# Cluster attention in a two-layer block: one VectorE operation writes the block matrix of the output products, where four ScalarE copies wrote it

## The chip, the core and the metric

The kernel runs on one NeuronCore of a Trainium2 chip. The metric is the device time of one execution in microseconds; the time before is the median of three runs. The engines are named as the profile names them: PE is TensorE (PEld its weight loads), DVE is VectorE, ACT is ScalarE, POOL is GpSimd, and SP is the queue that issues most DMAs.

## What is computed

Two layers are applied to an image batch `x` of shape (2, 96, 256, 256), each as `x = x + layer(group_norm(x))`. Layer 0 is windowed attention with a depthwise convolution; the change does not touch it. Layer 1 is cluster attention, cut here to what matters:

```
v = Wv x + bv ;  f = Wf x + bf            # 256 features = 8 heads of 32, 256 x 256 pixels
# fold: 64 blocks of 32 x 32 points per image; everything below is per block and head
centers, value_centers = 2x2 max pools of f and v          # 4 centres
sim  = sigmoid(beta + alpha * cos(centers, points))
mask = one_hot(argmax over the centres) ; sim = sim * mask
agg  = (sum over points of v * sim + value_centers) / (count of points + 1)
out  = sum over centres of agg * sim      # back to the points
out  = Wp out + bp
```

## The kernel before

Layer 0 runs first, in stages of its own. Layer 1 is `stage_cluster`, the last stage. It works through 128 blocks of 32x32 points (64 per image), one after another, two per turn of the hardware loop; each engine has its own instruction list, and semaphores tie them together. In each step of the loop three blocks are in work, and the order in which an engine takes them up is the order of the code in `step`.

Per step TensorE does the following. The eight projections of the next block (`unit`, L1504) are spread over the step as filler, into two halves of `ps_p`. Between them stand the small products of the current block and of the one behind it. For the block behind it the chain is: `agg` summed over the points with the masked similarities (L1570, L1575), folded over the four quarters of the points by a product with `stack` (L1583 for the sums, L1584 for the counts), copied to `aggt`, multiplied by the value weights (L1590), made into numerators `num` by VectorE (L1804, L1809), and multiplied by the output weights `wpt` (L1597). The product at L1597 is a 32x96 matrix in `ps_s`: 32 rows are 8 heads by 4 centres, 96 columns the output channels. It still has to be divided by the counts: VectorE makes the reciprocal `rc` (L1798, L1800).

The last products of a block (L1606) spread this matrix over the points: `simc` holds the similarities with its 128 rows as four quarters of the points by 32 rows. One product takes two quarters' rows at once, 64 of them, and so needs a matrix `gbd` in which the rows of the other quarter are zero. `gbd` is therefore 128 x 2 x 96: rows of quarter q hold the 32x96 matrix in half q % 2, and zeros in the other half. Before, the zeros are written once by a memset ahead of the loop, and for each block ScalarE makes four copies from `ps_s` with the scale `rc`, one into each quarter (L1685). TensorE waits for them at L1606. VectorE then adds the products to the image rows in `xs` (L1825), which SP writes out every eight blocks.

On VectorE the order at this place is: `num` (L1804, L1809), the reduction of projection 6 (L1712, `pool_max`), two operations on the cosines of the current block (L1814, L1817), the reduction of projection 7, and the two additions at L1825.

Of the kernel before, what the change touches and what calls it, by code (L numbers as in the profile page):

```python
# [57 lines left out]
def constants():  # L58

    ident = np.eye(P, dtype=np.float32)  # L60
    groups = np.zeros((C, C), np.float32)
    for g in range(0, C, GROUP):
        groups[g:g + GROUP, g:g + GROUP] = 1.0 / GROUP
    centre = (np.eye(C) - np.full((C, C), 1.0 / C)).astype(np.float32)
    mean = np.full((C, C), 1.0 / C, np.float32)
    part, halves = np.arange(P), P // B // (C // GROUP)
    pairs = (part[:, None] // halves == part[None] // halves).astype(np.float32) / halves
    fold = (part[:, None] % (P // B) // halves == np.arange(C)[None] // GROUP).astype(np.float32) / halves
    batch = (part[:, None] // (P // B) == np.arange(B)[None]).astype(np.float32)
    sel = np.zeros((P, C), np.float32)  # L70
    sel[::32] = 1.0
    channel, feature = np.arange(P), np.arange(HD)
    same = (channel[:, None] // D1 == channel[None] // D1).astype(np.float32)
    headc = (feature[:, None] // D1 == np.arange(H1 * NC1)[None] // NC1).astype(np.float32)
    headc = np.ascontiguousarray(headc.reshape(HD // P, P, -1).transpose(1, 0, 2))
    first = np.broadcast_to(np.arange(NC1, 0, -1, dtype=np.float32), (P, 64, NC1)).copy()
    return dict(c_sel=sel, c_stack=np.tile(np.eye(32, dtype=np.float32), (P // 32, 1)), c_pairs=pairs, c_fold=fold, c_batch=batch, c_same=same, c_headc=headc, c_first=first, c_ident=ident, c_groups=groups, c_centre=centre, c_mean=mean)

# [1287 lines left out]
def stage_cluster(nc, e):  # L1366
# [24 lines left out]
    with ExitStack() as ctx:  # L1391
        def sb(name, shape, dt=F32):
            return ctx.enter_context(nc.sbuf_tensor(f"cl_{name}", shape, dt))
# [18 lines left out]
        onesb = sb("onesb", [P, 1], BF16)  # L1412
        stack = sb("stack", [P, HM])

# [17 lines left out]
        agg = sb("agg", [P, K1 + 1])  # L1432
        cnt, rc = sb("cnt", [HM, 1]), sb("rc", [HM, 1])
        aggt = sb("aggt", [K1, HM + 1])
        num = sb("num", [P, F, HM])
# [16 lines left out]
        def _(sp):  # L1452
# [4 lines left out]
                     (wpo[:], a["L1_conv_Wp"]), (bp[:], column(a["L1_conv_bp"])),  # L1457
                     (same[:], a["c_same"]), (headc[:], a["c_headc"]), (stack[:], a["c_stack"]), (first[:], a["c_first"]),
                     (alpha[:], a["L1_conv_sim_alpha"].rearrange("(o n) -> o n", o=1).to_broadcast([P, 1])),
# [26 lines left out]
        def _(pe):  # L1486
            pe.wait_ge(w_in, 14 * 16)
            for w in (wfc, wvc):
# [4 lines left out]
            mm.then_inc(prep_mm, 1)  # L1493
            pe.wait_ge(prep, 7)
            for b in range(B):
# [19 lines left out]
                def step(t, m, has):  # L1515
# [64 lines left out]
                    if Ck:  # L1580
                        after(pe, S["agg_sb"], 1, i - 1, 1)
                        pe.nop().then_inc(e.passed, 1)
                        nc.tensor.matmul(ps_s[0:K1, 0:HM], agg[:, 0:K1], stack[:], start=True, stop=True)  # L1583
                        nc.tensor.matmul(ps_s[0:HM, HM:HM + 1], stack[:], agg[:, K1:K1 + 1], start=True, stop=True).then_inc(S["at_mm"], 1)  # L1584
                    if A:
                        unit(i + 1, n, 5)
                    if Ck:
                        after(pe, S["at_sb"], 1, i - 1, 1)
                        for f in range(F):
                            mm = nc.tensor.matmul(ps_s[:, f * HM:(f + 1) * HM], wvt[:, f * P:(f + 1) * P], aggt[:, 0:HM], start=True, stop=True)  # L1590
                        mm.then_inc(S["av_mm"], 1)
# [21 lines left out]
        def _(act):  # L1613
            act.preload_act_table_set("natural_log_exp_and_others")
            act.wait_ge(prep, 7)
            for b in range(B):
# [18 lines left out]
                def step(t, m, has):  # L1635
# [38 lines left out]
                    if Ck:  # L1674
                        after(act, S["at_mm"], 1, i - 1, 1)
                        nc.scalar.copy(aggt[:], ps_s[0:K1, 0:HM + 1]).then_inc(S["at_sb"], 1)
                    if has(t + 2):
                        after(act, S["gt_mm"], 2, i, 2)
                        stage(t + 2, i + 2, m)
                    if Ck:  # L1680
                        after(act, S["gg_mm"], 1, i - 1, 1)
                        after(act, S["rc_sb"], 1, i - 1, 1)
                        after(act, S["o_mm"], 2, i - 1)
                        for q in range(Q):
                            last = nc.scalar.activation(gbd[q * HM:(q + 1) * HM, q % 2, :], ps_s[0:HM, 0:C], ACT.Copy, scale=rc[:])  # L1685
                        last.then_inc(S["gbd_sb"], 1)
                pipeline(act, NB, U, 2, 1, step)

        @block.vector
        def _(dve):  # L1690
            for x in (g[C:K1], ):
                nc.vector.memset(x, 1.0).then_inc(prep, 1)
            nc.vector.memset(onesb[:], 1.0).then_inc(prep, 1)
            nc.vector.memset(gbd[:], 0.0).then_inc(prep, 1)
            nc.vector.memset(lnsc[:], float(0.5 * np.log(SC))).then_inc(prep, 1)
            dve.wait_ge(w_in, 14 * 16)
            dve.wait_ge(prep_mm, 1)
            nc.vector.tensor_copy(wft[:].rearrange("k (f c) -> k f c", f=F), ps_gt[0:K1, 0:2, :]).then_inc(prep, 1)
            nc.vector.tensor_copy(wvt[:].rearrange("k (f c) -> k f c", f=F), ps_gt[0:K1, 2:4, :]).then_inc(prep, 1)
            nc.vector.tensor_copy(wpt[:].rearrange("c f k -> c (f k)"), ps_s[:, 0:F * C]).then_inc(prep, 1)  # L1700
            dve.wait_ge(prep, 7)
            for b in range(B):
# [13 lines left out]
                def step(t, m, has):  # L1716
# [183 lines left out]
```

## Time and profile before

| | us |
|---|---|
| median of 3 runs | 9203.42 (9200.89 to 9213.81) |
| the profiled execution's own time | 9193.74 |
| its span, first to last instruction | 9192.2 |
| TensorE busy in the span | 7978.2 (87%) |
| VectorE busy | 6005.1 (65%) |
| ScalarE busy | 5144.7 (56%) |
| mean granted TensorE clock | 0.945 of 2.4 GHz |

The profile is one execution. Its page gives busy times over all stages; the trace answers narrower questions. A timeline row reads: start, length, engine, line, operation, what it writes <- what it reads, shapes, count of instructions in the group, and in brackets how long the engine was idle before it and what ended that. A row marked x16 is one group of 16 instructions; matmuls of 32-bit data appear as two instructions each. The ends of matmuls are modelled, so that a group may seem to begin a little before the one ahead has ended. A row of windows reads: the stretch and its length, busy time and count of PE, PEld, DVE, ACT and POOL, PEclk, DMA share, GB/s; PEclk is the granted TensorE clock, 1.00 for 2.4 GHz and 0.50 for 1.2 GHz.

### The profile page before, as it was taken

To read this page: it belongs to the slowest core of one execution; us is meant where nothing else is said; L and a number is where in the kernel's file an instruction comes from. 1 tells how busy PE (TensorE), PEld (TensorE's weight loads), DVE (VectorE), ACT (ScalarE), POOL (GpSimd) and SP (SyncE) were. 2 spreads that over 40 slices of the span, in tenths; PEclk is the share of its full clock that TensorE was granted. 3 is DMA by queue.
4 is the path that set the end of the run, shared out by engine and by line. 5 is a ranking of instruction groups with operands and counts; after the bars stand their busy time and mean duration, and the time that the engine had idled before them with its cause. 6 is when DMAs were issued, how large, how long until landed. Compare 5 with 4: busy or idle time off the path is not lost. (4 is left out here: it accounts for less than half of the span.)

```text
span 9192.2 us, 166994 instructions
## 1 busy us (share of the span) xinstructions
PE 7978.2 (87%) x47797; PEld 3852.4 (42%) x47797; DVE 6005.1 (65%) x11949; ACT 5144.7 (56%) x8164; POOL 2023.5 (22%) x2821
## 2 busy tenths in 40 slices
PE   2988999999999999996989989997777999879988
PEld 0324555555555555553222235542223444434443
DVE  6346777777777777775444456664446777767776
ACT  2985777777777777775766632222113444434444
POOL 0003444444444444443332212220000000000000
PEclk9998999999999999998998889998888999989998
DMA  7663343333333333332998899999992121021220
GB/s 268 202 189 99 108 121 117 107 107 119 121 106 108 115 120 111 107 107 76 272 284 266 267 259 310 308 301 285 284 284 65 44 55 47 22 64 32 55 55 28
DMA packets 1122543, 1376.87 MB, mean 150 GB/s; under 512 B 122482, under 2 KB 930482, under 8 KB 1103666
## 3 DMA queue, kind: packets, MB, share of 16 engines
q1 hardware_dynamic: 855280, 1149.86, 42.1%
q0 software_dynamic: 30672, 110.12, 4.5%
q10 hardware_dynamic: 236530, 116.22, 4.2%
q8 instruction: 21, 0.34, 0.0%
q14 instruction: 40, 0.33, 0.0%
HBM read 605.65 MB, written 483.26 MB: 118 GB/s over the span
## 5 line engine op out<-in xcount | busy, mean ns | idle before, releaser
L658 DVE TENSOR_REDUCE at_mx<-at_psS 128x2 f32<-128x512 f32 x2888 | 1891.8, 686 | 110.9 <-PE at_psS L483 40.1
L581 ACT ACTIVATE at_pr<-at_psT 128x1024 f32<-128x1024 f32 x1444 | 1440.7, 1026 | 461.5 <-PE at_psT L493 461.5
L483 PE MATMUL at_psS<-at_ks,at_qs 96*128 96x256 bf16 x5776 | 1002.0, 275 | 47.7 <-DVE at_mx L658 3.2
L493 PE MATMUL at_psT<-at_qs,at_ks 98*128 98x256 bf16 x5776 | 874.9, 273 | 38.8 <-DMA at_qs<-at_nmt 38.1
L1203 PE MATMUL cv_ps<-cv_hin,cv_band 128*128 128x390 f32 x2304 | 773.9, 495 | 79.4 <-POOL cv_band L1191 69.4
L505 PE MATMUL at_psO<-at_pr,at_vs 128*32 128x256 f32 x11552 | 773.6, 385 | 2.1 <-ACT at_pr L581 2.1
L1241 DVE TENSOR_TENSOR cv_z<-cv_d,cv_hin 64x1152 f32<-64x1152 f32 x384 | 548.7, 1429 | 294.8 <-ACT cv_d L1220 288.8
L483 PEld LDWEIGHTS at_psS<-at_ks,at_qs 96*128 96x128 bf16 x5776 | 481.2, 98 | 553.8 <-DVE at_mx L658 431.1
L1326 PE MATMUL ct_ps<-ct_zin,ct_w 96*96 96x512 f32 x1024 | 551.9, 701 | 163.5 <-DVE ct_out L1355 135.5
L493 PEld LDWEIGHTS at_psT<-at_qs,at_ks 98*128 98x128 bf16 x5776 | 530.1, 97 | 259.2 <-issue 197.4
L1504 PE MATMUL cl_ps_p<-cl_g,cl_wvt 97*128 97x512 f32 x1024 | 621.8, 693 | 0.3 <-DVE cl_vc L1712 0.2
L1504 PE MATMUL cl_ps_p<-cl_g,cl_wft 97*128 97x512 f32 x1024 | 579.4, 649 | 46.7 <-ACT cl_g L1623 45.1
L1203 PEld LDWEIGHTS cv_ps<-cv_hin,cv_band 128*128 128x128 f32 x2304 | 430.4, 190 | 423.9 <-issue 59.1
L1629 ACT ACTIVATE cl_fsq<-cl_ps_p 128x512 f32<-128x512 f32 x512 | 304.4, 594 | 484.8 <-PE cl_ps_p L1504 484.1
L1220 ACT ACTIVATE cv_d<-cv_ps,cv_bias 128x1170 f32<-128x1170 f32 x192 | 237.5, 1237 | 594.4 <-PE cv_ps L1203 588.7
L1712 DVE TENSOR_REDUCE cl_vc<-cl_ps_p 128x2 f32<-128x512 f32 x512 | 354.1, 692 | 315.3 <-PE cl_ps_p L1504 315.1
L1108 DVE SCALAR_TENSOR_TENSOR ex_yt<-ex_tin,shift,ex_pr 96x512 f32<-96x512 f32 x256 | 263.9, 1108 | 440.7 <-PE ex_pr L1015 440.7
L566 PE MATMUL at_psM<-at_rcp,at_wp 128*96 128x512 f32 x722 | 398.6, 634 | 164.7 <-DVE at_rcp L689 164.7
L505 PEld LDWEIGHTS at_psO<-at_pr,at_vs 128*32 128x32 f32 x11552 | 301.5, 109 | 486.3 <-ACT at_pr L581 284.5
L1338 ACT ACTIVATE ct_uin<-ct_uin,ct_shift 96x1024 f32<-96x1024 f32 x128 | 140.1, 1141 | 566.3 <-DMA ct_uin<-summed 566.3
L974 POOL TENSOR_TENSOR ex_ut<-ex_xin,ex_tin 96x2048 f32<-96x2048 f32 x64 | 289.3, 4520 | 699.9 <-DVE ex_tin L1100 699.9
L746 POOL TENSOR_TENSOR at_parts<-at_rest,at_parts 128x512 f32 (+1 forms) x361 | 418.2, 1158 | 65.3 <-POOL at_parts L744 62.3
(217 smaller groups left out, 13530.1 us busy)
## 6 DMA issues: line engine op xcount, KB each, us to landing
at_qs<-at_parts SPq DMA_DIRECT2D x2166, 64.0 KB, 2.5
at_ks<-at_parts SPq DMA_DIRECT2D x2166, 64.0 KB, 2.5
cv_hin<-hidden SPq DMA_DIRECT2D x192, 594.0 KB, 5.4
hidden_sum<-cv_z ACTq DMA_DIRECT2D x192, 576.0 KB, 6.8
ct_zin<-hidden_sum SPq DMA_DIRECT2D x126, 768.0 KB, 16.8
hidden<-ex_hida SPq DMA_DIRECT2D x72, 1056.0 KB, 5.8
at_ys<-y_normed POOLq DMA_DIRECT2D x152, 384.0 KB, 5.4
stats_xin<-x SPq DMA_DIRECT2D x24, 2048.0 KB, 7.2
```

Of the source, the lines that this page charges most:

```text
L483: mm = nc.tensor.matmul(psS[:, u % 2, (h % 2) * TOK:(h % 2 + 1) * TOK], qs[0:KQ, m, h, b * TOK + nt * P:b * TOK + nt * P + P], ks[0:KQ, m, ...
L493: mm = nc.tensor.matmul(psT[:, u % 2, h % 2, kt * TOK:(kt + 1) * TOK], ks[0:KM, m, h, b * TOK + kt * P:b * TOK + kt * P + P], qs[0:KM, m, ...
L505: mm = nc.tensor.matmul(psO[h * VW:(h + 1) * VW, b * TOK:(b + 1) * TOK], vs[:, m, b * 2 + kt, h * VW:(h + 1) * VW], pr[:, 2 * b + h // 2, ...
L566: nc.tensor.matmul(psM[0:C, :], wp[:], rcp[:], start=True, stop=True).then_inc(p_mm, 1)
L581: nc.scalar.activation(pr[:, u].rearrange("p h k n -> p h (k n)"), psT[:, u % 2, :, :], ACT.Exp).then_inc(t_exp, 1)
L658: nc.vector.tensor_reduce(mx[:, 2 * hp:2 * hp + 2, b * 2 + nt], psS[:, u % 2, :].rearrange("p (h k) -> p h k", h=2), AX.X, ALU.max).then_i ...
L746: nc.gpsimd.tensor_tensor(part[:, 2, :], rest[:], part[:, 1, :], ALU.subtract).then_inc(qk_lo, 1)
L1203: mm = nc.tensor.matmul(ps[:, m % 2, j, 0:JN * NO].rearrange("p (k b o) -> p (k b) o", k=JN, b=B), band[:, m, sh].rearrange("p s r -> p (s ...
L1241: nc.vector.tensor_tensor(z[rows, m].rearrange("p k b w -> p (k b) w"), d[rows, m % 2].rearrange("p j (q o) -> p (j q) o", o=WB + 1)[:, :, ...
L1326: mm = nc.tensor.matmul(ps[:, s, :], w2[:, k, :], zin[:, m, k, :, s, :], start=(k == 0), stop=(k == G - 1))
L1504: nc.tensor.matmul(ps_p[:, u % 2, :], w[:, f * P:(f + 1) * P], g[:, m, h * T:(h + 1) * T], start=True, stop=True).then_inc(S["p_mm"], 1)
L1712: nc.vector.tensor_reduce(dst[:, m, f, 2 * h:2 * h + 2], ps_p[:, u % 2, :].rearrange("p (r k c) -> p k r c", k=2, c=BS // 2), AX.XY, ALU.m ...
```

## The change

The four copies on ScalarE go, and so does the memset of `gbd`. Instead the product with the output weights is made four times, once into each of the four column groups of TensorE, so that `ps_s` holds the same 32x96 matrix in all 128 rows. One VectorE operation, behind the reduction of projection 6, multiplies it by `rc` and by a constant `odd` (128x2, 1 where the quarter of the row has the parity of the half, else 0), and writes all of `gbd`. For that `rc`, and the counts it is made from, must stand in all 128 rows: `stack` grows from 128x32 to 128x128 columns, so that L1584 writes the counts to 128 rows, and `aggt`, `cnt` and `rc` have 128 rows. One more constant is loaded at the start.

```diff
-    c_stack=np.tile(np.eye(32, dtype=np.float32), (P // 32, 1))
+    c_stack=np.tile(np.eye(32, dtype=np.float32), (P // 32, P // 32)), c_odd=odd
+    odd = (np.arange(P)[:, None] // 32 % 2 == np.arange(2)[None]).astype(np.float32)
...
     # TensorE
-    nc.tensor.matmul(ps_s[0:K1, 0:HM], agg[:, 0:K1], stack[:], start=True, stop=True)
-    nc.tensor.matmul(ps_s[0:HM, HM:HM + 1], stack[:], agg[:, K1:K1 + 1], start=True, stop=True).then_inc(S["at_mm"], 1)
+    nc.tensor.matmul(ps_s[0:K1, 0:HM], agg[:, 0:K1], stack[:, 0:HM], start=True, stop=True)
+    nc.tensor.matmul(ps_s[:, HM:HM + 1], stack[:], agg[:, K1:K1 + 1], start=True, stop=True).then_inc(S["at_mm"], 1)
...
     for f in range(F):
-        mm = nc.tensor.matmul(ps_s[0:HM, 0:C], num[:, f, :], wpt[:, f, :], start=(f == 0), stop=(f == F - 1))
+        for q in range(Q):
+            mm = nc.tensor.matmul(ps_s[q * HM:(q + 1) * HM, 0:C], num[:, f, :], wpt[:, f, :],
+                                  start=(f == 0), stop=(f == F - 1), skip_group_check=True)
     mm.then_inc(S["gg_mm"], 1)
...
     # ScalarE
-    nc.scalar.copy(aggt[:], ps_s[0:K1, 0:HM + 1]).then_inc(S["at_sb"], 1)
+    nc.scalar.copy(aggt[:], ps_s[:, 0:HM + 1]).then_inc(S["at_sb"], 1)
...
-    if Ck:
-        after(act, S["gg_mm"], 1, i - 1, 1)
-        after(act, S["rc_sb"], 1, i - 1, 1)
-        after(act, S["o_mm"], 2, i - 1)
-        for q in range(Q):
-            last = nc.scalar.activation(gbd[q * HM:(q + 1) * HM, q % 2, :], ps_s[0:HM, 0:C], ACT.Copy, scale=rc[:])
-        last.then_inc(S["gbd_sb"], 1)
...
     # VectorE
-    nc.vector.memset(gbd[:], 0.0).then_inc(prep, 1)
...
     if A:
         pool_max(i + 1, n, 6)
+    if Ck:
+        after(dve, S["gg_mm"], 1, i - 1, 1)
+        after(dve, S["rc_sb"], 1, i - 1, 1)
+        after(dve, S["o_mm"], 2, i - 1)
+        nc.vector.scalar_tensor_tensor(out=gbd[:], in0=ps_s[:, 0:C].unsqueeze(1).to_broadcast([P, 2, C]), scalar=rc[:],
+                                       in1=odd[:].unsqueeze(2).to_broadcast([P, 2, C]),
+                                       op0=ALU.mult, op1=ALU.mult).then_inc(S["gbd_sb"], 1)
```

VectorE's list in the loop at this place, before (the names are those of the tiles with the stage's prefix; REGISTER_ALU and ISA rows are bookkeeping of the loop; the line numbers are the kernel before's):

```order
L1809 TENSOR_TENSOR cl_num<-cl_num,cl_headc 128x64 [waits cl_nums]
L93 REGISTER_ALU
L1712 TENSOR_REDUCE cl_vc<-cl_ps_p 128x2 [waits cl_p_mm]
L1814 TENSOR_SCALAR cl_cos<-cl_cos,cl_alpha,cl_beta 128x256 [waits cl_cos_sb]
L93 ISA
L1817 TENSOR_SCALAR cl_z<-cl_cos 128x256 [waits cl_zs]
```

The same place on VectorE in the changed kernel:

```order
L1804 TENSOR_TENSOR cl_num<-cl_num,cl_headc 128x64 [waits cl_nums]
L94 REGISTER_ALU
L1707 TENSOR_REDUCE cl_vc<-cl_ps_p 128x2 [waits cl_p_mm]
L1811 SCALAR_TENSOR_TENSOR cl_gbd<-cl_ps_s,cl_rc,cl_odd 128x192 [waits cl_o_mm,cl_rc_sb,cl_gg_mm]
L1816 TENSOR_SCALAR cl_cos<-cl_cos,cl_alpha,cl_beta 128x256 [waits cl_cos_sb]
L94 ISA
L1819 TENSOR_SCALAR cl_z<-cl_cos 128x256 [waits cl_zs]
```

The operation on `gbd` now stands between the reduction of projection 6 and the two operations on the cosines, and waits for TensorE there.

TensorE's list in the loop from L1583 to the products with `gbd`, before:

```order
L1583 MATMUL cl_ps_s<-cl_stack,cl_agg 97x32 [waits cl_agg_sb]
L1584 MATMUL cl_ps_s<-cl_agg,cl_stack 32x1
L93 REGISTER_ALU
L1504 MATMUL cl_ps_p<-cl_g,cl_wvt 128x512 [waits cl_pooled]
L1590 MATMUL cl_ps_s<-cl_aggt,cl_wvt 128x32 [waits cl_at_sb]
...
L1597 MATMUL cl_ps_s<-cl_wpt,cl_num 32x96 [waits cl_nums]
L1597 MATMUL cl_ps_s<-cl_wpt,cl_num 32x96
L93 REGISTER_ALU
L1504 MATMUL cl_ps_p<-cl_g,cl_wvt 128x512 [waits cl_pooled]
L1606 MATMUL cl_ps_o<-cl_simc,cl_gbd 96x256 [waits cl_o_done,cl_sc_sb,cl_gbd_sb]
```

The same stretch on TensorE in the changed kernel:

```order
L1584 MATMUL cl_ps_s<-cl_stack,cl_agg 97x32 [waits cl_agg_sb]
L1585 MATMUL cl_ps_s<-cl_agg,cl_stack 128x1
L94 REGISTER_ALU
L1505 MATMUL cl_ps_p<-cl_g,cl_wvt 128x512 [waits cl_pooled]
L1591 MATMUL cl_ps_s<-cl_aggt,cl_wvt 128x32 [waits cl_at_sb]
...
L1599 MATMUL cl_ps_s<-cl_wpt,cl_num 32x96 [waits cl_nums]
L1599 MATMUL cl_ps_s<-cl_wpt,cl_num 32x96 x7
L94 REGISTER_ALU
L1505 MATMUL cl_ps_p<-cl_g,cl_wvt 128x512 [waits cl_pooled]
L1609 MATMUL cl_ps_o<-cl_simc,cl_gbd 96x256 [waits cl_o_done,cl_sc_sb,cl_gbd_sb]
```

Nothing changes its place on TensorE: the count product has 128 output rows instead of 32, and the product with `wpt` is there eight times instead of twice.

## Rows read from the trace of the kernel before

**Rows 1.** Windows of the cluster stage, one per image: length, busy us (count) per engine.

```profile
6986.51:8053.68 1067.17, 964.08 (x6363) 459.47 (x6363) 779.12 (x2244) 502.85 (x1243) 0.00 (x0) 0.93 0.14 38
...
8125.94:9169.57 1043.63, 937.32 (x6363) 451.14 (x6363) 776.89 (x2244) 500.65 (x1243) 0.00 (x0) 0.96 0.15 39
```

**Rows 2.** Timeline of TensorE in one block at full clock.

```profile
8196.15 0.52 PE L1597 MATMUL cl_ps_s<-cl_wpt,cl_num 128*32 128x96 f32 x4 [0.15 <-DVE cl_num L1809]
...
8196.59 1.13 PE L1504 MATMUL cl_ps_p<-cl_g,cl_wvt 97*128 97x512 f32 x2
...
8198.20 1.11 PE L1606 MATMUL cl_ps_o<-cl_simc,cl_gbd 64*96 64x256 f32 x8 [0.48 <-ACT cl_gbd L1685]
...
8201.90 1.12 PE L1504 MATMUL cl_ps_p<-cl_g,cl_wft 97*128 97x512 f32 x2
...
8202.96 1.07 PE L1542 MATMUL cl_ps_dn<-cl_fsq,cl_headc 128*32 128x256 f32 x16
...
8206.97 0.54 PE L1570 MATMUL cl_ps_s<-cl_gt,cl_simm 128*32 128x97 f32 x16
...
8209.41 0.33 PE L1583 MATMUL cl_ps_s<-cl_stack,cl_agg 128*97 128x32 f32 x2 [0.82 <-ACT cl_agg L1673]
...
8209.82 1.12 PE L1504 MATMUL cl_ps_p<-cl_g,cl_wvt 97*128 97x512 f32 x2
...
8210.78 0.53 PE L1590 MATMUL cl_ps_s<-cl_aggt,cl_wvt 97*128 97x32 f32 x4
...
8211.15 1.10 PE L1504 MATMUL cl_ps_p<-cl_g,cl_wvt 97*128 97x512 f32 x2
```

**Rows 3.** The same timeline, VectorE and ScalarE, from the end of that block.

```profile
8196.03 0.69 DVE L1712 TENSOR_REDUCE cl_vc<-cl_ps_p 128x2 f32<-128x512 f32 x1
...
8196.64 0.41 DVE L1814 TENSOR_SCALAR cl_cos<-cl_cos,cl_alpha,cl_beta 128x256 f32<-128x256 f32 x1
8196.78 1.36 ACT L1685 ACTIVATE cl_gbd<-cl_ps_s,cl_rc 32x96 f32<-32x96 f32 x4 [1.41 <-PE cl_ps_s L1597]
...
8197.76 0.69 DVE L1712 TENSOR_REDUCE cl_vc<-cl_ps_p 128x2 f32<-128x512 f32 x1 [0.39 <-PE cl_ps_p L1504]
...
8199.77 1.41 DVE L1825 SCALAR_TENSOR_TENSOR cl_xs<-cl_ps_o,cl_bp,cl_xs 96x512 f32 x2 [1.32 <-PE cl_ps_o L1606]
```

**Rows 4.** Instructions of L1685: who waited for it (us, times), whole run.

```profile
PE cl_ps_o L1606: 47.0, 98
```

**Rows 5.** Timeline of a block with a stretch at half clock, TensorE and ScalarE.

```profile
7156.78 0.33 PE L1583 MATMUL cl_ps_s<-cl_stack,cl_agg 128*97 128x32 f32 x2 [0.82 <-ACT cl_agg L1673]
...
7160.84 2.08 PE L1504 MATMUL cl_ps_p<-cl_g,cl_wvt 97*128 97x512 f32 x2
7161.03 1.37 ACT L1685 ACTIVATE cl_gbd<-cl_ps_s,cl_rc 32x96 f32<-32x96 f32 x4 [2.03 <-PE cl_ps_s L1597]
...
7162.85 2.02 PE L1606 MATMUL cl_ps_o<-cl_simc,cl_gbd 64*96 64x256 f32 x8
```

**Rows 6.** Windows from one L1583 to the next, windows of clock falls, and a long stretch.

```profile
8209.41:8225.56 16.15, 14.51 (x102) 7.02 (x103) 12.47 (x37) 8.11 (x20) 0.00 (x0) 1.00 0.00 0
...
7156.78:7175.43 18.65, 17.63 (x102) 8.00 (x102) 12.48 (x37) 8.18 (x20) 0.00 (x0) 0.82 0.00 0
7175.43:7191.78 16.35, 14.59 (x103) 7.11 (x103) 12.61 (x38) 8.07 (x20) 0.00 (x0) 1.00 0.00 0
...
7159.00:7165.80 6.80, 6.80 (x17) 2.47 (x16) 3.12 (x11) 1.33 (x5) 0.00 (x0) 0.50 0.00 0
...
7210.20:7217.00 6.80, 6.80 (x17) 2.47 (x16) 3.02 (x11) 1.44 (x5) 0.00 (x0) 0.50 0.00 0
...
8621.00:8971.00 350.00, 313.49 (x2218) 151.70 (x2216) 269.30 (x779) 174.97 (x434) 0.00 (x0) 1.00 0.21 54
```

**Rows 7.** VectorE's instructions of the stage by line: mean ns of one.

```profile
L1740 DVE SCALAR_TENSOR_TENSOR cl_nwt<-cl_nwt,cl_rcn 128x8 f32<-128x8 f32 x126 | 21.0, 167 | 4.4
```

**Rows 8.** SP's queue at the start of the stage: start, length of the issue.

```profile
6932.31 0.42 SPq L1462 DMA_DIRECT2D cl_first<-c_first  x1
```

More of the change, by code:

```diff
@@ L76, in constants @@
     first = np.broadcast_to(np.arange(NC1, 0, -1, dtype=np.float32), (P, 64, NC1)).copy()
-    return dict(c_sel=sel, c_stack=np.tile(np.eye(32, dtype=np.float32), (P // 32, 1)), c_pairs=pairs, c_fold=fold, c_batch=batch, c_same=same, c_headc=headc, c_first=first, c_ident=ident, c_groups=groups, c_centre=centre, c_mean=mean)
+    return dict(c_sel=sel, c_stack=np.tile(np.eye(32, dtype=np.float32), (P // 32, P // 32)), c_odd=odd, c_pairs=pairs, c_fold=fold, c_batch=batch, c_same=same, c_headc=headc, c_first=first, c_ident=ident, c_groups=groups, c_centre=centre, c_mean=mean)
 class Env:
@@ L1412, in stage_cluster @@
         onesb = sb("onesb", [P, 1], BF16)
-        stack = sb("stack", [P, HM])
+        stack, odd = sb("stack", [P, P]), sb("odd", [P, 2])
         xs = sb("xs", [C, 2, BS, W])
@@ L1432, in stage_cluster @@
         agg = sb("agg", [P, K1 + 1])
-        cnt, rc = sb("cnt", [HM, 1]), sb("rc", [HM, 1])
-        aggt = sb("aggt", [K1, HM + 1])
+        cnt, rc = sb("cnt", [P, 1]), sb("rc", [P, 1])
+        aggt = sb("aggt", [P, HM + 1])
         num = sb("num", [P, F, HM])
@@ L1457, in _ @@
                      (wpo[:], a["L1_conv_Wp"]), (bp[:], column(a["L1_conv_bp"])),
-                     (same[:], a["c_same"]), (headc[:], a["c_headc"]), (stack[:], a["c_stack"]), (first[:], a["c_first"]),
+                     (same[:], a["c_same"]), (headc[:], a["c_headc"]), (stack[:], a["c_stack"]), (odd[:], a["c_odd"]), (first[:], a["c_first"]),
                      (alpha[:], a["L1_conv_sim_alpha"].rearrange("(o n) -> o n", o=1).to_broadcast([P, 1])),
@@ L1486, in _ @@
         def _(pe):
-            pe.wait_ge(w_in, 14 * 16)
+            pe.wait_ge(w_in, 15 * 16)
             for w in (wfc, wvc):
@@ L1493, in _ @@
             mm.then_inc(prep_mm, 1)
-            pe.wait_ge(prep, 7)
+            pe.wait_ge(prep, 6)
             for b in range(B):
@@ L1589, in step @@
                         for f in range(F):
-                            mm = nc.tensor.matmul(ps_s[:, f * HM:(f + 1) * HM], wvt[:, f * P:(f + 1) * P], aggt[:, 0:HM], start=True, stop=True)
+                            mm = nc.tensor.matmul(ps_s[:, f * HM:(f + 1) * HM], wvt[:, f * P:(f + 1) * P], aggt[0:K1, 0:HM], start=True, stop=True)
                         mm.then_inc(S["av_mm"], 1)
@@ L1614, in _ @@
             act.preload_act_table_set("natural_log_exp_and_others")
-            act.wait_ge(prep, 7)
+            act.wait_ge(prep, 6)
             for b in range(B):
@@ L1693, in _ @@
             nc.vector.memset(onesb[:], 1.0).then_inc(prep, 1)
-            nc.vector.memset(gbd[:], 0.0).then_inc(prep, 1)
             nc.vector.memset(lnsc[:], float(0.5 * np.log(SC))).then_inc(prep, 1)
-            dve.wait_ge(w_in, 14 * 16)
+            dve.wait_ge(w_in, 15 * 16)
             dve.wait_ge(prep_mm, 1)
@@ L1700, in _ @@
             nc.vector.tensor_copy(wpt[:].rearrange("c f k -> c (f k)"), ps_s[:, 0:F * C]).then_inc(prep, 1)
-            dve.wait_ge(prep, 7)
+            dve.wait_ge(prep, 6)
             for b in range(B):
@@ L1797, in step @@
                         after(dve, S["at_sb"], 1, i - 1, 1)
-                        nc.vector.tensor_scalar(cnt[:], aggt[0:HM, HM:HM + 1], 1.0, None, ALU.add).then_inc(S["cnt_sb"], 1)
+                        nc.vector.tensor_scalar(cnt[:], aggt[:, HM:HM + 1], 1.0, None, ALU.add).then_inc(S["cnt_sb"], 1)
                         after(dve, S["cnt_sb"], 1, i - 1, 1)
```

## The prediction

> **What bounds the kernel now.** I read the page first; its busy shares are means over all stages, and the change touches the last one alone. The window table of that stage [rows 1] shows its two halves, one per image: TensorE is busy 90% of each, VectorE 73 to 74%, ScalarE 47 to 48%. So TensorE is the bound, and what counts is the time in which it waits or runs at half its clock.
>
> The timeline of one block at full clock shows where it waits [rows 2]: after the products at L1597 and the last projection (L1504 at 8196.59) it sits idle for 0.48 us until the four copies at L1685 are done, and only then starts L1606. ScalarE begins those copies at 8196.78 and needs 1.36 us for the four [rows 3]. Over the run L1606 waits 98 times for L1685, 47.0 us in all [rows 4]: 0.48 us on average, so the block shown is typical. In 30 of the 128 blocks there is no such wait.
>
> Those 30 are the blocks in which the clock falls. In the one shown [rows 5] the last projection takes 2.08 us instead of 1.13, the copies end at 7161.03 + 1.37 = 7162.40, and L1606 starts at 7162.85 because only then is the projection through. The windows [rows 6] give the price: a granted clock of 0.50 (1.2 GHz) from 7159.0 to 7165.8, a block of 18.65 us against 16.15 to 16.35 at 1.00 (2.4 GHz); I take 16.25, so a half-clock block costs 2.4 us more. The next fall shown comes at 7210.2, 51.2 us later, and a stretch of 350 us in the second image has none at all.
>
> **The change part by part.**
> *The wait.* Where nothing holds TensorE, it begins a group about 0.06 us before the modelled end of the group ahead: L1542 starts at 8202.96, and the projection ahead of it ends at 8201.90 + 1.12 = 8203.02 [rows 2]. So L1606 could start at 8197.72 - 0.06 = 8197.66 instead of 8198.20: 0.54 us a block. Over the run: 47.0 + 98 x 0.06 = 53 us.
>
> *Is the new operation done by then?* It starts when the products end. Sixteen small matmuls in four column groups are in the trace already: L1570 has the same output shape but one column more, and its 16 take 0.54 us where the four of L1597 take 0.52 [rows 2]. So they end at 8196.15 + 0.54 = 8196.69. VectorE is then just through with its reduction (8196.03 + 0.69 = 8196.72) [rows 3]. ScalarE started 0.11 us after the products' end, so I put VectorE at 8196.80. The operation's shape, 128x192 with two tensor inputs and a scalar per partition, is not in the trace. Bounds: 0.17 us for the same operation on 128x8 [rows 7] and 0.71 us for it on 96x512 (two in 1.41 us) [rows 3]. On a line between them 192 elements take 0.17 + 184/504 x 0.54 = 0.37 us; L1814, 256 elements in 0.41 us, is near. So it is ready at 8197.17, 0.49 us before TensorE wants it; with the upper bound, at 8197.51, still before. Its price is hidden behind the last projection whatever the value.
>
> The Trainium skill speaks against this part. "TensorE: Matmul & The Clock Gate", Part 3 (The mechanism), says that a weight load overlaps running matmuls only when its row group differs, and four column groups share their rows. By it the 12 added loads would be exposed and the products end later. Here the trace differs: L1570 also loads all its weights into column groups on the same rows and has 16 loads and matmuls done in 0.54 us. What the rule would cost is the third rival below.
>
> *What queues behind the new wait on VectorE.* L1814 and the operation behind it start 0.5 us later, which pushes the last reduction from 8197.76 to about 8197.9; it ends at 8198.6. Its customers are the second projection of the next block and, through the queue, L1825, which now starts at 8199.77 [rows 3] and would start at 8199.23. So 0.6 us of slack is left. ScalarE loses 1.36 us a block that nothing waited for except L1606.
>
> *The wider matmul at L1584.* Its weights grow from 32 to 128 columns. Now L1583 and L1584 together take 8209.41 to 8209.82, 0.41 us for four instructions; the four of L1590, all with 128 columns, take 8210.78 to 8211.15, 0.37 us [rows 2]. So it could save 0.04 us; with both loads fully exposed at the L1590 pace (0.09 each) it could cost 0.18. I take nothing, by L1590, which has the shape. Its copy on ScalarE has 33 columns as before, and the counts on VectorE still one element a partition: nothing.
>
> *Setup.* One more load is issued ahead of the first image rows; an issue there takes 0.42 us [rows 8], and the first rows are what ScalarE waits for: 0.5 us once. The memset that goes is off that path.
>
> *The clock.* In a half-clock block there is no wait to take away, so those blocks stay at 18.65 us while the others shrink to 15.71; each block more or fewer at half clock is now worth 2.94 us. How many there will be is the largest unknown. The fall shown sets in at 7159.0, 2.2 us after L1583 at 7156.78 [rows 5], behind the wait for agg (0.82 us) and the thin products that follow. The change leaves that place alone, so I expect falls to go on there. But they do not come in every block, and other block lengths put them elsewhere. Where they come 51.2 us apart it is one block in three (18.65 + 2 x 16.25), which over the whole stage would be 42; there were 30. I take a third of the way, 34: +4 x 2.94 = 12 us. The ends are none and one block in two (63).
>
> *Sum.* -53 + 12 + 0.5 = -40.5 us, against the profiled execution's own 9193.74 us: 9153. That execution lies 9.7 us below the median of the runs shown, which is what three or four half-clock blocks are worth; with the same distance the median comes to **9163 us**.
>
> **The rivals.**
> *The falls thin out.* Less idle time per block could leave TensorE too busy to be throttled. For it: the stretch of 350 us without a fall [rows 6] shows that blocks of this make-up can run at full clock for long. Against it: the wait removed is not the one ahead of the fall. With 10 falls left: -53 - 20 x 2.94 = -112, a median of 9092; with 20, 9122; with none, 9063. The Trainium skill has a rule that leads here ("TensorE: Matmul & The Clock Gate", Part 1, What's actually happening): the default state is throttled, and activity releases it.
>
> *The falls come more often*, the rival on the other side. Shorter blocks meet the throttle in every second block instead of every third: its place is the stretch that begins behind L1583 and ends in the next block's first projections, its price 2.94 us a block, and it decides at 30 + 53/2.94 = 48 half-clock blocks, where the gain is used up. With 52 the median is 9216, with 63 it is 9248. For it: in the regular stretches three blocks with one fall take 51.2 us, and two blocks of 15.71 and 18.65 repeat just as well. Against it: nothing that TensorE does ahead of the fall gets thinner.
>
> *The 16 products run one after another.* The four at L1597 reach the next projection after 0.44 us (8196.15 to 8196.59) [rows 2]; sixteen would take 1.76, 1.32 more, less the 0.54 gained: +0.78 x 128 = +100 us, a median of 9303. L1570 and L1542 speak against it.
>
> *The wait goes but something else holds the block*, for instance L1825 or the reductions behind VectorE's new operation: about 9203, no change. Against it: 0.6 us of slack there, and VectorE idle 1.32 us before L1825 [rows 3].
>
> **How the numbers follow.** Forecast with 28 to 41 falls (9145 to 9184): 0.57. Falls thin out: 0.18. Falls more often: 0.15, half of it up to 52 falls. Sixteen in a row: 0.04. Another holder: 0.06. A difference of 0.2%, 18 us, is about what can be told from no change, so faster means below 9185: 0.57 less 0.03 at its upper edge, plus 0.18, 0.72. Within: 0.03, 0.07 of the second rival and 0.06 of the last, 0.16. Slower: 0.08 and 0.04, 0.12. The range takes the forecast, half of the thinning, half of the other clock case and the last case, about 0.8: 9090 to 9215.
>
> **What would show it.** Right: in the new profile L1606 has hardly any wait for the gbd tile, the operation takes 0.3 to 0.45 us, a full-clock block 15.6 to 15.8 us, the products at L1597 still about 0.54, and the last reduction waits for TensorE as before. Wrong: a full-clock block above 16 us (another holder, or the products in a row), or a count of half-clock blocks far from 34, which moves the time by 2.94 us each and can undo or triple the gain.

## The result

The changed kernel takes 9163.45 us (median of 9 runs, 9138.81 to 9178.70), the kernel before 9200.14 us in the same session (9187.07 to 9223.59): a ratio of 0.9957, 95% interval 0.9942 to 0.9971. It is faster by 0.43%, about as much as forecast. A second session gave 9147.12 against 9173.69 us, 0.9972 with the interval 0.9955 to 0.9988. One term of the prediction, the number of blocks in which the clock falls, was too small: 4 more were forecast, and 8 and 13 more were found. The runs below show that the falls take back some 45 of the 68 us that the change saves where there are none: 30 us for the added falls, and 14 us, which the prediction had counted, because blocks with a fall had no wait to lose.

The profiled execution of the changed kernel took 9138.81 us. The head of its page:

```profile
span 9137.3 us, 169622 instructions
...
PE 7959.0 (87%) x49333; PEld 3858.2 (42%) x49333; DVE 6052.3 (66%) x12076; ACT 4970.0 (54%) x7652; POOL 2022.5 (22%) x2821
```

VectorE gained 47 us, ScalarE lost 175, and TensorE got 1536 instructions more (12 a block). The windows of the two images, which answer to [rows 1] (length, busy time and count of PE, PEld, DVE, ACT, POOL, then PEclk, DMA share, GB/s):

```profile
6963.80:8029.00 1065.20, 964.94 (x7150) 465.89 (x7150) 805.08 (x2315) 416.63 (x992) 0.00 (x0) 0.92 0.16 43
...
8098.00:9115.20 1017.20, 935.86 (x6976) 451.72 (x6975) 787.42 (x2262) 408.93 (x973) 0.00 (x0) 0.93 0.15 40
```

The clock is what stands out: 0.92 and 0.93 where it was 0.93 and 0.96.

One block at full clock, TensorE and VectorE, which answers to [rows 2] and [rows 3]:

```profile
8131.40 0.54 PE L1599 MATMUL cl_ps_s<-cl_wpt,cl_num 128*32 128x96 f32 x16 [0.18 <-DVE cl_num L1804]
8131.87 1.12 PE L1505 MATMUL cl_ps_p<-cl_g,cl_wvt 97*128 97x512 f32 x2
8132.01 0.42 DVE L1811 SCALAR_TENSOR_TENSOR cl_gbd<-cl_ps_s,cl_rc,cl_odd 128x192 f32<-128x192 f32 x1
8132.34 0.40 DVE L1816 TENSOR_SCALAR cl_cos<-cl_cos,cl_alpha,cl_beta 128x256 f32<-128x256 f32 x1
...
8132.93 1.11 PE L1609 MATMUL cl_ps_o<-cl_simc,cl_gbd 64*96 64x256 f32 x8
8133.03 0.69 DVE L1707 TENSOR_REDUCE cl_vc<-cl_ps_p 128x2 f32<-128x512 f32 x1
...
8134.45 1.40 DVE L1827 SCALAR_TENSOR_TENSOR cl_xs<-cl_ps_o,cl_bp,cl_xs 96x512 f32 x2 [0.72 <-PE cl_ps_o L1609]
...
8144.11 0.33 PE L1584 MATMUL cl_ps_s<-cl_stack,cl_agg 128*97 128x32 f32 x2 [0.82 <-ACT cl_agg L1676]
8144.27 0.36 PE L1585 MATMUL cl_ps_s<-cl_agg,cl_stack 128*128 128x1 f32 x2
8144.49 1.10 PE L1505 MATMUL cl_ps_p<-cl_g,cl_wvt 97*128 97x512 f32 x2
```

The new operation starts 0.07 us behind the end of the products (8131.94) and is through at 8132.43; TensorE comes to L1609 at 8132.93 with no idle time in brackets. TensorE's waits over the stage (waited for, us in all, times, longest), beside [rows 4]:

```profile
PE cl_ps_s L1584 <- ACT cl_agg L1676: 104.2, 128, 0.8
...
PE cl_ps_o L1609 <- DVE cl_gbd L1811: 2.2, 4, 0.5
```

So the wait of 47.0 us is gone. The wait for agg stands as before. Windows from one L1584 to the next, beside [rows 6]:

```profile
7058.08:7076.69 18.61, 17.52 (x114) 8.20 (x115) 13.09 (x38) 6.77 (x16) 0.00 (x0) 0.82 0.00 0
...
7092.40:7111.01 18.61, 17.52 (x114) 8.07 (x115) 13.03 (x38) 6.77 (x16) 0.00 (x0) 0.82 0.76 178
7111.01:7126.72 15.71, 14.45 (x115) 7.07 (x115) 12.80 (x38) 6.74 (x16) 0.00 (x0) 1.00 0.16 33
7126.72:7145.32 18.60, 17.52 (x114) 8.06 (x115) 13.03 (x38) 6.88 (x16) 0.00 (x0) 0.82 0.00 0
7145.32:7161.03 15.71, 14.45 (x115) 7.06 (x115) 12.81 (x38) 6.74 (x16) 0.00 (x0) 1.00 0.00 0
7161.03:7176.73 15.70, 14.44 (x114) 7.06 (x115) 12.80 (x38) 6.74 (x16) 0.00 (x0) 1.00 0.00 1
7176.73:7192.45 15.72, 14.45 (x115) 7.08 (x115) 12.82 (x38) 6.74 (x16) 0.00 (x0) 1.00 0.00 0
7192.45:7208.16 15.71, 14.44 (x114) 7.06 (x115) 12.81 (x38) 6.74 (x16) 0.00 (x0) 1.00 0.00 0
7208.16:7226.76 18.60, 17.52 (x114) 8.21 (x115) 13.11 (x38) 6.76 (x16) 0.00 (x0) 0.82 0.46 146
```

A block at 1.00 takes 15.71 us where it took 16.15 to 16.35; one with a fall takes 18.61 where it took 18.65. A fall is a stretch of 6.83 us at half the clock (1.2 GHz). Falls now come mostly in groups of three or four, in every second block, and four or so undisturbed blocks follow. Three falls by themselves:

```profile
7060.38:7067.21 6.83, 6.83 (x30) 2.76 (x29) 3.73 (x11) 0.00 (x0) 0.00 (x0) 0.50 0.00 0
...
7094.52:7101.35 6.83, 6.83 (x29) 2.50 (x28) 3.53 (x12) 0.15 (x1) 0.00 (x0) 0.50 0.39 91
7128.65:7135.48 6.83, 6.83 (x29) 2.53 (x29) 3.35 (x12) 0.33 (x1) 0.00 (x0) 0.50 0.00 0
```

They are 34.1 us apart; before, the regular ones were 51.2 us apart.

**Where the time went.** The stage, from the first product at L1583 (after: L1584) in the first block to the same product in the last, took 2183.1 us before and 2151.4 after, 31.7 less. Its blocks, taken as in the windows above: 92 at 1.00 and 30 with a fall before, 84 and 38 after. Five blocks at the ends of the two images are left out of these counts: the clock is low there for 38 to 68 us at a stretch, in every version. The two profiled executions differ by 54.9 us; 22.7 us of the rest lie ahead of the stage, in code that is the same in both but for the stage's setup (one more load, one memset less): the first L1583 stands at 6986.5 us, the first L1584 at 6963.8. That start moves by itself: in the fourteen traces of this study it lies between 6960.1 and 7006.5. Stages, blocks and waits are therefore compared by the traces below, and whole times only with their intervals.

### The profile page after: what moved, and what is told of

It reads as the page before. It is cut to its first block and busy times, and to the rows that moved or that the text cites. A ratio compares the mean times of both kernels' runs of the same rounds, so it can differ in the third digit from the quotient of the medians.

```text
span 9137.3 us, 169622 instructions
## 1 busy us (share of the span) xinstructions
PE 7959.0 (87%) x49333; PEld 3858.2 (42%) x49333; DVE 6052.3 (66%) x12076; ACT 4970.0 (54%) x7652; POOL 2022.5 (22%) x2821
```

## The experiments

All ratios stand against the kernel before in the same session on the same chip. The sessions differ (the median of the kernel before was 9173.69 to 9200.14 us), so rows of different sessions compare by ratios, not by times. "Half" is the number of blocks with a fall, in the one profiled execution.

| version | time, us | ratio (95%) | full-clock block, us | half | wait for gbd, us x times |
|---|---|---|---|---|---|
| before, first and second trace | 9200.14 | 1 | 16.23, 16.25 | 30, 29 | 47.0 x98, 47.2 x99 |
| after, first and second trace | 9163.45 | 0.9957 (0.9942 to 0.9971) | 15.71, 15.71 | 38, 42 | 2.2 x4 |
| e1 products only | 9175.67 | 0.9994 (0.9970 to 1.0017) | 16.25 | 26 | 52.1 x102 |
| e2 two ScalarE operations | 9156.24 | 0.9960 (0.9931 to 0.9988) | 15.98 | 23 | 2.8 x4 |
| e9 the same, scales later | 9169.67 | 0.9973 (0.9956 to 0.9991) | 15.71 | 41 | 2.8 x4 |
| e3 operation twice | 9168.44 | 0.9978 (0.9954 to 1.0002) | 15.70 | 39 | 3.5 x4 |
| e4 operation four times | 9151.98 | 0.9972 (0.9949 to 0.9994) | 16.23 | 15 | 56.3 x113 |
| e5 operation behind the cosines | 9138.19 | 0.9958 (0.9942 to 0.9974) | 15.77 | 34 | 2.2 x4 |
| e6 after, a needless product | 9026.16 | 0.9847 (0.9814 to 0.9880) | 15.71 | 0 | 2.2 x4 |
| e10 before, the same product | 9115.87 | 0.9913 (0.9882 to 0.9943) | 16.23 | 0 | 59.6 x128 |
| e7 after, agg copied first | 8903.20 | 0.9688 (0.9649 to 0.9726) | 14.68 | 0 | 2.2 x4 |
| e8 before, agg copied first | 8976.86 | 0.9774 (0.9743 to 0.9805) | 15.20 | 0 | 59.6 x128 |

Where the wait for `gbd` is on TensorE's path, its count is 128 less the blocks with a fall: 98, 99, 102 and 113 times beside 30, 29, 26 and 15.

**Theory:** the gain is the wait for the four copies, and nothing else in the change costs or saves time on TensorE; what the clock's falls do is a separate matter. **Rivals:** the sixteen products or the wider counts cost TensorE time that the wait hides; VectorE's longer list costs something; the falls follow from the change itself.

### The two halves of the change apart

e1 keeps the products in four column groups and the counts in 128 rows, and makes `gbd` by four ScalarE copies again.

```diff
-    (VectorE) nc.vector.scalar_tensor_tensor(out=gbd[:], ...)
+    (ScalarE) for q in range(Q):
+        last = nc.scalar.activation(gbd[q * HM:(q + 1) * HM, q % 2, :], ps_s[q * HM:(q + 1) * HM, 0:C], ACT.Copy, scale=rc[q * HM:(q + 1) * HM])
```

> The TensorE half of the change alone: the 16 products in four column groups and the counts in 128 rows are there, but gbd is still written by four ScalarE copies, each now from the rows of its own quarter. My theory (the gain is the wait for the copies, TensorE's new work costs nothing): a full-clock block of 16.2 to 16.3 us as before, the products 0.54 us, L1606's wait for the copies about 0.48 us as before, the time within 15 us of the kernel before. Rival, the 16 products or the wider count product cost TensorE time: a full-clock block of 16.4 us or more. Rival, the gain comes from the new products themselves: 15.7 us without VectorE's operation.

The ratio is 0.9994 and includes 1. The block stays at 16.25 us and the wait is back; its timeline:

```profile
7247.59 0.54 PE L1599 MATMUL cl_ps_s<-cl_wpt,cl_num 128*32 128x96 f32 x16 [0.18 <-DVE cl_num L1812]
...
7248.19 1.37 ACT L1688 ACTIVATE cl_gbd<-cl_ps_s,cl_rc 32x96 f32<-32x96 f32 x4 [1.32 <-PE cl_ps_s L1599]
...
7249.61 1.11 PE L1609 MATMUL cl_ps_o<-cl_simc,cl_gbd 64*96 64x256 f32 x8 [0.43 <-ACT cl_gbd L1688]
```

So the TensorE half of the change is free; the rival that it costs something falls.

e2 keeps that half too and lets ScalarE make `gbd` in two operations on all 128 rows, with scales `rco` = rc x odd that VectorE makes.

```diff
+    (VectorE, behind rc) nc.vector.tensor_scalar(rco[:], odd[:], rc[:], None, ALU.mult)
+    (ScalarE) for h in range(2):
+        last = nc.scalar.activation(gbd[:, h, :], ps_s[:, 0:C], ACT.Copy, scale=rco[:, h:h + 1])
```

> The changed kernel with gbd written on ScalarE after all, by two operations over all 128 rows with scales rc*odd that VectorE makes ahead (128x2). My theory (what counts is only that gbd is ready before the last projection ends, 0.49 us after VectorE's operation ends now): two operations of about 0.33 us end some 0.26 us later than VectorE's one of 0.42, still in time: a full-clock block of 15.7 us, no wait for gbd, the time within 25 us of the changed kernel (half-clock blocks differ in number). Rival, moving the work off ScalarE is what gains: a full-clock block near 16.2 us.

The wait is gone as expected, but a block takes 15.98 us, not 15.7. The timeline shows why:

```profile
7214.67 0.23 DVE L1805 TENSOR_SCALAR cl_rco<-cl_odd,cl_rc 128x2 f32<-128x2 f32 x1
7214.81 0.28 DVE L1809 TENSOR_TENSOR cl_num<-cl_ps_s,cl_vcb 128x32 f32<-128x32 f32 x2
...
7215.40 0.54 PE L1599 MATMUL cl_ps_s<-cl_wpt,cl_num 128*32 128x96 f32 x16 [0.45 <-DVE cl_num L1814]
```

`rco` stands ahead of `num` on VectorE, and TensorE waits 0.45 us for `num` instead of 0.18: just the 0.27 us a block. e9 moves `rco` behind `num` and changes nothing else.

> The two ScalarE operations again (scales rc x odd), but the scales are made behind num instead of ahead of it. Theory: the 0.27 us a block that the two-operation version lost was VectorE's scale operation standing ahead of num, which made the products with wpt start later; with it behind num a full-clock block is 15.70 to 15.75 us and L1609 has no wait for gbd. Rival: the two ScalarE operations themselves cost it (their end, or what ScalarE does later): the block stays at 15.95 to 16.0 us. The time depends on the count of half-clock blocks, 2.9 us each: 9140 to 9175 by the theory with 30 to 40 of them.

```profile
7224.66 0.22 DVE L1814 TENSOR_SCALAR cl_rco<-cl_odd,cl_rc 128x2 f32<-128x2 f32 x1
7224.79 0.54 PE L1599 MATMUL cl_ps_s<-cl_wpt,cl_num 128*32 128x96 f32 x16 [0.18 <-DVE cl_num L1811]
...
7225.40 0.57 ACT L1688 ACTIVATE cl_gbd<-cl_ps_s,cl_rco 128x96 f32<-128x96 f32 x2 [1.32 <-PE cl_ps_s L1599]
```

The idle time ahead of the products is 0.18 us again and the block 15.71 us. So one operation on VectorE and two on ScalarE do equally well, as long as no operation is put ahead of `num`; four on ScalarE, from the same 128 rows, bring the wait back (e1). What the product in 128 rows gives is that `gbd` can be written in so few operations.

### How much cover the operation has

e3 puts one needless copy of the operation ahead of it, e4 three.

```diff
+    for x in extra:        # one tile in e3, three in e4
+        nc.vector.scalar_tensor_tensor(out=x[:], ...)     # as for gbd
     nc.vector.scalar_tensor_tensor(out=gbd[:], ...)
```

> The changed kernel with VectorE's operation made twice, first into a tile nobody reads. My theory (0.49 us of cover behind the last projection): ready about 0.35 to 0.42 us later, still in time: a full-clock block of 15.7 to 15.75 us, no wait for gbd. Rival, VectorE's operation is on the path: about 0.4 us more, 16.1 us.

> The changed kernel with VectorE's operation made four times, three of them into tiles nobody reads. My theory: 1.05 to 1.25 us later, less the cover of 0.49: a wait for gbd of 0.5 to 0.75 us and a full-clock block of 16.3 to 16.5 us, a half-clock block hardly longer; the time 40 to 80 us above the changed kernel. Rival, VectorE's time at this place doesn't matter (the shorter chain comes from elsewhere): 15.7 us. Rival, VectorE itself is the bound: 1.2 us more in every block, 16.9 us.

Twice costs nothing: 15.70 us a block, no wait. Four times brings the wait back:

```profile
7202.82 1.07 DVE L1813 SCALAR_TENSOR_TENSOR cl_extra<-cl_ps_s,cl_rc,cl_odd 128x192 f32<-128x192 f32 x3
7203.81 0.41 DVE L1816 SCALAR_TENSOR_TENSOR cl_gbd<-cl_ps_s,cl_rc,cl_odd 128x192 f32<-128x192 f32 x1
7204.27 1.11 PE L1610 MATMUL cl_ps_o<-cl_simc,cl_gbd 64*96 64x256 f32 x8 [0.46 <-DVE cl_gbd L1816]
```

Its block is the kernel before's, 16.23 us, a little below the bounds expected. But the time is not above that of the changed kernel: the ratios overlap, and the stage took 2145.7 us, against 2151.4 and 2163.1. It had 15 falls, half as many as the kernel before, for a reason that no run shows. That was the first sign that the falls are worth as much as the wait.

e5 puts the operation behind the two cosine operations (0.40 + 0.29 us).

```diff
+    nc.vector.tensor_scalar(cos...), nc.vector.tensor_scalar(z...)
     nc.vector.scalar_tensor_tensor(out=gbd[:], ...)
-    nc.vector.tensor_scalar(cos...), nc.vector.tensor_scalar(z...)
```

> The changed kernel with VectorE's operation moved behind the two operations on the cosines (L1816, L1819). My theory: it starts about 0.65 to 0.7 us later, less the cover of 0.49: a wait for gbd of about 0.2 us, a full-clock block of 15.85 to 15.95 us. Rival, the place on VectorE doesn't matter: 15.7 us.

This missed: the block is 15.77 us and there is no wait.

```profile
7250.39 0.54 PE L1599 MATMUL cl_ps_s<-cl_wpt,cl_num 128*32 128x96 f32 x16 [0.18 <-DVE cl_num L1804]
7250.85 0.40 DVE L1809 TENSOR_SCALAR cl_cos<-cl_cos,cl_alpha,cl_beta 128x256 f32<-128x256 f32 x1
...
7251.49 0.41 DVE L1817 SCALAR_TENSOR_TENSOR cl_gbd<-cl_ps_s,cl_rc,cl_odd 128x192 f32<-128x192 f32 x1
7251.96 1.11 PE L1609 MATMUL cl_ps_o<-cl_simc,cl_gbd 64*96 64x256 f32 x8
```

The operation starts 1.10 us behind the start of the products, where in the changed kernel it is 0.61. The cosines push it back by 0.49 us, not by their 0.69, mainly since the first one does not wait for the products: it starts at 7250.85, 0.08 us ahead of their end. The operation on `gbd` ends at 7251.90, 0.06 us ahead of L1609: the 0.49 us use up the cover, and the block is 0.06 us longer.

### The falls of the clock

e6 puts a needless product (97x128x256, result unused) into TensorE's wait for agg, in the changed kernel; e10 does the same in the kernel before.

```diff
+    after(pe, S["pooled"], UN, i + 1, 4)
+    nc.tensor.matmul(ps_p[:, 1, 0:256], wvt[:, 0:P], g[:, n, 0:256], start=True, stop=True)
     after(pe, S["agg_sb"], 1, i - 1, 1)
```

> The changed kernel with one product added on TensorE that nobody needs (97x128 by 256 columns, about 0.43 us), put into the wait of 0.82 us for agg ahead of L1584, into a half of ps_p that the next projection overwrites. My theory (the clock falls belong to the thin stretch around L1584): no block gets longer, 15.7 us, and the falls at that place end: the 38 half-clock blocks go, some 110 us less, about 9050. Rival, the falls go by the length of the blocks or by another place: as many half-clock blocks, about 9163. Rival, the added product costs TensorE its time: 0.4 us a block more.

> The kernel before with the needless product (97x128x256, result unused) in TensorE's wait for agg. Theory: falls of the clock belong to the stretch behind that wait, so here too all blocks run at 1.00; a block stays at 16.23 us, with the wait for the copies at about 0.48 us in all 128 of them, and the time is that of the changed kernel with the same product plus 0.53 us x 128 = 68 us, some 1.5% below the kernel before less 68: 9085 to 9105. Rival (the wait for the copies causes falls of its own): some half-clock blocks are left, each 2.4 us, and the time is 9110 or more with 10 of them.

In neither is a single fall left in the blocks (the low stretches at the ends of the images stay). In e6 the place looks like this:

```profile
7073.94 0.59 PE L1584 MATMUL cl_ps_p<-cl_g,cl_wvt 97*128 97x256 f32 x2
7074.92 0.33 PE L1587 MATMUL cl_ps_s<-cl_stack,cl_agg 128*97 128x32 f32 x2 [0.39 <-ACT cl_agg L1679]
...
7216.37:7232.09 15.72, 14.88 (x116) 7.44 (x117) 12.82 (x38) 6.73 (x16) 0.00 (x0) 1.00 0.74 179
```

TensorE still waits 0.39 us there, the block is as long as before (15.71 us), and the stage is done in 2040.1 us, 117 us less than the mean of the two traces of the changed kernel (2157.3). In the kernel before, the stage goes from 2181.0 (mean of two traces) to 2108.4 us, 72.6 less. The falls alone account for that: 40 falls (mean of 38 and 42) at 18.61 - 15.71 = 2.90 us are 116 us, and 29.5 (mean of 30 and 29) at 18.65 - 16.23 = 2.42 are 71. A needless product of 0.59 us in each block, which takes 0.43 us of idle time away and gives nothing to the result, brought the kernel before 0.9%. TensorE does not idle less in the block of e10 than in the changed kernel's:

```profile
7216.11:7232.46 16.35, 15.03 (x104) 7.41 (x105) 12.52 (x37) 8.14 (x20) 0.00 (x0) 1.00 0.00 0
7232.46:7248.65 16.19, 14.98 (x105) 7.42 (x105) 12.45 (x37) 8.06 (x20) 0.00 (x0) 1.00 0.47 150
```

16.35 - 15.03 = 1.32 us and 16.19 - 14.98 = 1.21 us are idle here, without a fall; in the changed kernel 15.71 - 14.45 = 1.26 us, with 38 and 42. So it is not the sum of the idle time that decides. What remains is the place of the wait or its length: the longest wait in a block of e10 is the one for `gbd`, 0.43 us in the mean (23.9 us in 55 blocks of the first image), and no fall follows it; the wait for agg that the falls follow is 0.82 us. No run parts place from length.

The whole time of e10, 9115.87 us, came out above its range of 9085 to 9105, and above the 9110 at which I had put a rest of falls; there were none, and its stage differs from e6's by 68.3 us where 68 was expected. The rest of the gap between the two lies ahead of the stage, which started at 6988.1 us in e10 and at 6964.9 in e6, and in the two sessions.

With no falls, then, the change is worth what the waits say: 2108.4 - 2040.1 = 68.3 us, 0.53 us a block.

e7 removes the wait for agg itself: ScalarE copies agg ahead of the two operations on `rn`, not behind them. e8 is the same move in the kernel before.

```diff
+    nc.scalar.copy(agg[:], ps_s[:, 0:K1 + 1]).then_inc(S["agg_sb"], 1)
     nc.scalar.activation(rn[:], rn[:], ACT.Ln, scale=SC)
     nc.scalar.activation(rn[:], rn[:], ACT.Exp, bias=lnsc[:], scale=-0.5)
-    nc.scalar.copy(agg[:], ps_s[:, 0:K1 + 1]).then_inc(S["agg_sb"], 1)
```

> The changed kernel with ScalarE's copy of agg moved ahead of its two operations on rn (Ln and Exp), in the 0.57 us in which ScalarE waits for VectorE. Theory: TensorE's wait of 0.82 us at L1584 goes, a full-clock block of 14.9 to 15.1 us, and with the thin stretch shorter the falls end: about 9000. Rival, the falls stay: 9163 less 84 x 0.75, about 9100. Rival, the copy ahead delays rn and with it VectorE's cosines: no gain.

> The kernel before with the same move of agg's copy. Theory: a full-clock block of 15.4 to 15.5 us with the wait for the four copies still 0.48 us, few or no half-clock blocks: about 9075. With the falls gone from both, the changed kernel with this move should be faster by 0.54 x 126 = 68 us than this one. Rival, in this order the wait for the copies is covered by something else: the two equal.

```profile
7075.20 1.13 PE L1505 MATMUL cl_ps_p<-cl_g,cl_wvt 97*128 97x512 f32 x2
7075.38 0.24 ACT L1671 COPY cl_agg<-cl_ps_s 128x98 f32<-128x98 f32 x1
...
7076.17 0.28 PE L1584 MATMUL cl_ps_s<-cl_stack,cl_agg 128*97 128x32 f32 x2
...
7178.95:7193.63 14.68, 14.23 (x115) 7.15 (x114) 12.82 (x37) 6.73 (x17) 0.00 (x0) 1.00 0.00 0
```

L1584 has no idle time ahead of it, a block takes 14.68 us, and all blocks run at 1.00. In e7 and in e8 the block came out shorter than expected, 14.68 instead of 14.9 to 15.1 us and 15.20 instead of 15.4 to 15.5, and both times lie some 100 us below the expected ones: 1.03 us of each block is gone, where the expectations had 0.6 to 0.8. In e7 L1584 starts 0.16 us ahead of the modelled end of the projection (7075.20 + 1.13 = 7076.33), and the next projection starts 0.34 us behind it instead of 0.38; with the wait of 0.82 us that makes 1.02. e7 is the best version of this study, 3.1% below the kernel before. Between e7 and e8 lie 0.52 us a block and 74 us in all: once more the worth of the change without falls (66.3 us of the 74 lie in the stage).

### Is the count of falls the program's own?

Both kernels unaltered, in a second profiled execution.

> The changed kernel, unaltered, in a second profiled execution: is the count of half-clock blocks (38 in the first) the program's own, and does the start of the stage (6963.8 us) repeat? Theory: full-clock block 15.71 us again; the count repeats within 2 or 3, since the falls belong to the pattern of the block; the start of the stage moves by up to some 20 us, as it does between the other kernels, whose code ahead of it is the same. Rival: the count is a matter of the execution and comes out at 25 to 32, as in the kernel before.

> The kernel before, unaltered, in a second profiled execution. Theory: full-clock block 16.23 us, 30 to 35 half-clock blocks, start of the stage anywhere between 6960 and 7010 us. Rival: the count is a matter of the execution and comes out at 15 to 25, as with the other version of 16.23 us a block, which had four operations for one.

38 and 42 falls in the changed kernel, 30 and 29 in the kernel before; the blocks repeat to 0.02 us. The 42 lies just outside the two or three that I had allowed, but far from the rival's 25 to 32; the 29 lies just below my 30 to 35. The stages were 2151.4 and 2163.1 us against 2183.1 and 2179.0: 23.8 us less in the mean. So more falls belong to the changed kernel. All versions that keep the wait of 0.82 us for agg bear this out: those of 15.70 to 15.77 us a block have 34 to 42 falls, e2 with 15.98 us has 23, those of 16.23 to 16.25 us have 15 to 30. But it is not the block length alone that sets the number: e4 has the kernel before's 16.23 us and 15 falls in place of 30.

The place of the falls is the same in all of them. In the ten traces that have falls there are 317 (the sum of the column "half"), and each sets in 1.82 to 2.53 us behind the first product after the wait for agg (L1583 in the kernel before).

## Why the prediction came out as it did

- **The wait.** Right. 0.54 us a block was predicted, from 16.25 to 15.71 us; it is 15.71, and e1 shows that the products alone bring none of it.
- **The operation in time.** Right, with the price a little off: 0.42 us instead of 0.37 (within 0.17 to 0.71). It starts 0.07 us behind the products instead of 0.11, so that it ends 0.50 us ahead of L1609, the 0.49 us of cover that I had worked out; e3, e4 and e5 confirm it from both sides.
- **The sixteen products.** Right: 0.54 us, as [rows 2] had it for L1570. The rule that I set against it stands in the Trainium skill, "TensorE: Matmul & The Clock Gate", Part 3 (The mechanism): a weight load overlaps only where its row group differs. Here twelve more loads on the same rows added 0.02 us (0.03 by the start of the next projection, 0.47 instead of 0.44 us behind theirs), so the measurement decides against exposed loads in this shape.
- **VectorE's queue and the wider counts.** Harmless, as said. The last reduction starts 1.63 us behind the products' start instead of 1.61, not 0.14 later, but it no longer waits for TensorE as I had written; it follows the cosines directly. L1584 and L1585 take 0.38 us together instead of 0.41: close to the 0.04 at the kind end of my bounds, where I took nothing. The 0.5 us of the setup can't be told from a start of the stage that moves by itself.
- **The clock: this step failed.** "I take a third of the way, 34: +4 x 2.94 = 12 us." There are 38 and 42 where before had 30 and 29: 10.5 more in the mean, at 2.90 us 30 us. The price of one fall was right (2.94 against 2.90), the count was not. The third of the way had no row behind it. The 42 that I had named ahead of it came out nearer, but by luck: it was one block in three throughout the stage, and the falls do not come like that. What happens in a group of falls is what I had given to the rival *the falls come more often*: "two blocks of 15.71 and 18.65 repeat just as well". A pair takes 15.71 + 18.61 = 34.32 us, and the falls come 34.13 apart, so each stands 0.19 us earlier behind L1584 than the one before (2.30, 2.12 and 1.93 us for the three shown). Then some four blocks go by without one. The rival's point of decision, 48 falls, was not reached. What I held against it, that nothing ahead of the fall gets thinner, was so (the wait for agg is 0.82 us as before) and did not keep the falls from becoming more.
- **The falls thin out.** Fell: less idle time per block did not release the clock. Its sentence from the Trainium skill (the same page, Part 1, What's actually happening: throttled by default, released by activity) is borne out all the same, at another place: e6 and e10 add work at the thin place and lose every fall. The 0.48 us wait that went brought no relief; 0.43 us less of the wait for agg did, and so did taking that wait away (e7, e8).
- **The distance of 9.7 us** between the profiled execution and the median I put down to three or four half-clock blocks. No run shows that. Within the nine runs of the changed kernel the time does go with the mean granted clock (9138.81 us at 0.946, 9178.70 at 0.940), but only a profiled run tells in which stage the clock was low, and the start of the stage, which moves by up to 46 us between traces, is room enough for the 9.7 us.
- **The sum.** With the count measured, the same working gives -53 + 10.5 x 2.90 + 0.5 = -22 us; the traces of the stage give -31.7 and -15.9, -23.8 in the mean. By them the -40.5 of the prediction was too much by some 17 us. The medians of the two sessions, -37 and -27, do not decide it: their intervals (-53 to -27 and -41 to -11 us) hold -40.5 as well. That the forecast of 9163 us met a median of 9163.45 is luck. The changed kernel's profiled execution took 9138.81 us where the sum had 9153, with 22.7 us gained ahead of the stage's first block, where the change touches nothing but the setup; and its median lies 24.6 us above that execution, where I had added 9.7.

What stays open: why a version has 15, 30 or 40 falls, why a group of falls ends when it does, and whether it is the place of the wait for agg or its length that brings them.

## What to carry to other kernels

A wait that is removed at full clock is worth less where the clock falls: count the half-clock blocks before and after, and price the wait and the falls apart. Where falls always begin behind the same short wait, that wait is the thing to remove; if it can't be, some needless work in it can still pay. An operation put on a free engine costs nothing as long as it ends before its reader is due, but one small operation ahead of a tensor that TensorE waits for (0.23 us, e2) costs its full length in every block.

## What the runs showed of the hardware

Three things I had not expected. First, 0.43 us of idle time of TensorE in a block, filled with a useless product, decides over all the falls of a stage: 117 us in the changed kernel and 73 in the kernel before. Second, a shorter block can meet more of them: 30 falls in 16.23 us blocks, 40 in 15.71 us blocks, so that a saving of 68 us at full clock came out as 24 in the stage. Third, all 317 falls of ten traces set in at one place, 1.82 to 2.53 us behind the first product after the wait for agg. And removing that wait outright (e7) saved more than the wait itself: 1.03 us a block where it was 0.82.
